# Node stages of a four-layer graph network on tiles of 128 nodes with resident rows

## What was changed

Nodes now lie in 98 columns of 128 consecutive nodes (padded to 12,544), walked in fourteen windows of seven columns by unrolled loops. A node stage loads all of its rows into on-chip buffers that hold the whole stage, and GpSimd issues its gathers one behind the other straight from the index tile; in L2b the scatters of the attention keys follow after all gathers. In DRAM a window's transfer is now made of pieces of 512 bytes (one node) where it was 5,120 bytes (ten nodes). The normalised rows are written by ScalarE instead of VectorE, VectorE runs two updates ahead, and the products have PSUM banks of their own. The search compares twice per column instead of three times, with windows of seven of which ScalarE scans six; the first edge of a node comes from a matrix product instead of a trip through DRAM. One transfer ahead of the attention pass takes the new order, too.

```diff
-NP, NW, WB = 125, 100, 10
-NPAIR = NW // (2 * WB)
+NP, NW, WB = 128, 98, 7
+NWIN = NW // WB
+NPAIR = NWIN // 2
+NPAD = NP * NW
+N_TAIL = N - NP * (NW - 1)
...
-DVE_WINDOWS = 2
+DVE_WINDOWS = 1
...
-            nc.gpsimd.iota(node_id[:, :], pattern=[[1, NW]], base=0, channel_multiplier=NW,
+            nc.gpsimd.iota(node_id[:, :], pattern=[[NP, NW]], base=0, channel_multiplier=1,
...
-                    for k, (half, op) in enumerate(((0, ALU.is_le), (0, ALU.is_equal), (1, ALU.is_le))):
-                        ins = nc.vector.tensor_scalar(found_junk[:, k, :], found[:, s, j, half * TE:(half + 1) * TE],
-                                                      node_id[:, w], 0.0, op, ALU.add, accum_out=tally[:, k, w])
+                    for k in range(2):
+                        ins = nc.vector.tensor_scalar(found_junk[:, k, :], found[:, s, j, k * TE:(k + 1) * TE],
+                                                      node_id[:, w], 0.0, ALU.is_le, ALU.add, accum_out=tally[:, k, w])
...
-            sp.wait_ge(c["dve_setup"].sem, c["dve_setup"].at(1))
-            sp.dma_start(edge_before[1:NP + 1, :], edge_end[:, NW - 1:NW], allow_slow_non_contiguous=True
-                         ).then_inc(setup_dma.sem, 16)
-            sp.wait_ge(setup_dma.sem, setup_dma.at(32))
-            sp.dma_start(first_edge[:, 0:1], edge_before[0:NP, :], allow_slow_non_contiguous=True
-                         ).then_inc(setup_dma.sem, 16)
-            sp.wait_ge(setup_dma.sem, setup_dma.at(48))
...
-    def nodes(t):
-        return t.rearrange("(p w) f -> p w f", p=NP)
+    def columns(k):
+        return slice(k * WB, (k + 1) * WB)
+
+    def node_rows(t, k):
+        return t[k * WB * NP:(k + 1) * WB * NP, :].rearrange("(w p) f -> p w f", p=NP)
...
-                load(0, 0)
-                load(0, 1)
-                with sp.Fori(0, NPAIR - 1) as i:
-                    for s in range(2):
-                        store(i, s)
-
-                        sp.wait_ge(c["batch_done"].sem, c["batch_done"].at(2 * i + s + 1))
-                        load(i + 1, s)
-                store(NPAIR - 1, 0)
-                store(NPAIR - 1, 1)
+                if messages:
+                    sp.wait_ge(c["dve_setup"].sem, c["dve_setup"].at(1))
+                for k in range(NWIN):
+                    load_nodes(sp, rows_in[:, columns(k), :], source, k, nodes_in[k].sem)
...
-                with pool.Fori(0, NPAIR) as i:
-                    for s in range(2):
-
-                        pool.wait_ge(idx_ready[s].sem, idx_ready[s].at(i + 1))
+                for k in range(NWIN):
+                    if messages:
+                        pool.wait_ge(c["table_out"].sem, c["table_out"].at(k + 1))
+                    for w in range(k * WB, (k + 1) * WB):
...
+        RING = 3
+        xb = sb(kind + "_xb", [NP, NW, F], at=buf)
+        agg = sb(kind + "_agg", [NP, NW if has_agg else RING * WB, wide], at=buf)
+        res = sb(kind + "_res", [NP, RING, WB, F], at=buf)
...
+                for k in range(NWIN):
+                    load_nodes(sp, xb[:, columns(k), :], x_in, k, nodes_in[k].sem)
+                    if k < 2 and kind == "L0":
+                        load_parts(k)
+                    if k < 2 and has_own:
+                        load_own(k)
+                for k in range(NWIN):
+                    if kind == "L0" and k + 2 < NWIN:
+
+                        sp.wait_ge(c["agg_scaled"].sem, c["agg_scaled"].at(k + 1))
+                        load_parts(k + 2)
+                    if has_own and k + 2 < NWIN:
+
+                        sp.wait_ge(c["agg_scaled"].sem, c["agg_scaled"].at(k + 1))
+                        load_own(k + 2)
+                    if has_table and k:
+                        sp.wait_ge(c["table_out"].sem, c["table_out"].at(k))
+                        store_nodes(sp, tab_out, k - 1, tab[:, (k - 1) % 2, :, :], tab_stored[(k - 1) % 2].sem)
+                    sp.wait_ge(c["normed"].sem, c["normed"].at(k + 1))
+                    store_nodes(sp, x_out, k, nx[:, k % 2, :, :], stored[k % 2].sem)
...
-                    def gather(i, s):
-
-                        pool.wait_ge(idx_ready[s].sem, idx_ready[s].at(i + 1))
-                        pool.sem_inc(pause.sem, 1)
-                        for j in range(WB):
-                            nc.gpsimd.indirect_dma_start(
-                                agg[:, s, j, :], None, run_rows,
-                                bass.IndirectOffsetOnAxis(ap=row_buf[:, s, j:j + 1], axis=0)
-                            ).then_inc(gathered[s].sem, 16)
-
-                    def scatter_kd(i, s):
-
-                        pool.wait_ge(idx_ready[2 + s].sem, idx_ready[2 + s].at(i + 1))
-                        pool.sem_inc(pause.sem, 1)
-                        for j in range(WB):
-                            nc.gpsimd.indirect_dma_start(
-                                kd_edge, bass.IndirectOffsetOnAxis(ap=spot_buf[:, s, j:j + 1], axis=0),
-                                kd_buf[:, s, j, :], None).then_inc(gathered[2 + s].sem, 16)
-
-                    if kind != "L2b":
-                        with pool.Fori(0, NPAIR) as i:
-                            gather(i, 0)
-                            gather(i, 1)
-                    else:
-
-                        for i in range(2):
-                            gather(i, 0)
-                            gather(i, 1)
-                        with pool.Fori(2, NPAIR) as i:
-                            for s in range(2):
-                                gather(i, s)
-                                scatter_kd(i - 2, s)
-                        for i in range(NPAIR - 2, NPAIR):
-                            scatter_kd(i, 0)
-                            scatter_kd(i, 1)
-                        for s in range(2):
-                            pool.wait_ge(gathered[2 + s].sem, gathered[2 + s].at(16 * WB * NPAIR))
+                    for w in range(NW):
+                        nc.gpsimd.indirect_dma_start(agg[:, w, :], None, run_rows,
+                                                     bass.IndirectOffsetOnAxis(ap=node_row[:, w:w + 1], axis=0)
+                                                     ).then_inc(rows_in_sem[w // WB].sem, 16)
+                    if kind == "L2b":
+                        for w in range(NW):
+                            if w % WB == 0:
+                                pool.wait_ge(c["table_out"].sem, c["table_out"].at(w // WB + 1))
+                            nc.gpsimd.indirect_dma_start(kd_edge, bass.IndirectOffsetOnAxis(ap=spot[:, w:w + 1], axis=0),
+                                                         kd_node[:, w, :], None).then_inc(gathered[2].sem, 16)
+                        pool.wait_ge(gathered[2].sem, gathered[2].at(16 * NW))
...
+                        update(k + 1)
+                    act.wait_ge(c["variance"].sem, c["variance"].at(k + 1))
+                    nc.scalar.activation(std[:, k % 2, :], mv[:, :, 1], ACT.Sqrt, bias=eps_ln[:, :]).then_inc(c["deviation"].sem, 1)
+                    act.wait_ge(c["scaled"].sem, c["scaled"].at(k + 1))
+                    act.wait_ge(stored[k % 2].sem, stored[k % 2].at(16 * (k // 2)))
+                    for j in range(WB):
+                        ins = nc.scalar.activation(nx[:, k % 2, j, :], res[:, k % RING, j, :], ACT.Identity,
+                                                   bias=drift[:, k % 2, j:j + 1], scale=std[:, k % 2, j:j + 1])
+                    ins.then_inc(c["normed"].sem, 1)
...
+                        ch.link(nc.vector.tensor_tensor(now, now, xb[:, columns(k), :], ALU.add))
                     for j in range(WB):
-                        ins = nc.vector.bn_stats(stats[:, j, :], res[:, s, j, :])
+                        ins = nc.vector.bn_stats(stats[:, j, :], now[:, j, :])
                     ch.link(ins)
-                    dve.sem_inc(pause.sem, 1)
                     for j in range(WB):
                         ins = nc.vector.bn_aggr(mv[:, j, :], stats[:, j, :])
                     ins.then_inc(c["variance"].sem, 1)
...
-                    dve.wait_ge(c["deviation"].sem, c["deviation"].at(n + 1))
-
-                    dve.wait_ge(stored[s].sem, stored[s].at(16 * i))
-                    ch.link(nc.vector.reciprocal(std[:, :], std[:, :]))
-                    for j in range(WB):
-                        ins = nc.vector.tensor_scalar(nx[:, s, j, :], res[:, s, j, :], mv[:, j, 0:1], std[:, j:j + 1],
-                                                      ALU.subtract, ALU.mult)
-                    ins.then_inc(c["normed"].sem, 1)
+                    if k and has_table:
+                        table(k - 1)
+                    dve.wait_ge(c["variance"].sem, c["variance"].at(k + 1))
+                    dve.wait_ge(c["deviation"].sem, c["deviation"].at(k + 1))
+                    ch.link(nc.vector.reciprocal(std[:, k % 2, :], std[:, k % 2, :]))
```

(227 more changed lines are left out.)

493 lines of the change are left out of this document (202 added, 291 removed).

## What the kernel has to compute

```python
def step(x, y): return layernorm(x + y)          # (v - mean) / sqrt(var + 1e-5) per node
# L0: y = gelu(bn([x, mean over edges of gelu(bn(x[dst]) @ W1 + b1)]) @ W2 + b2), grouped by src
# L1: ef = (relu(edge_attr @ We1 + be1) @ We2 + be2) * sigmoid(w * Wt + bt)
#     y = x + segment_sum(relu([x[src], ef] @ Wn1 + bn1) @ Wn2 + bn2, dst)
# L2: two graph convolutions with dinv[src] * dinv[dst], self loops, relu, and x inside the last relu
# L3: y = segment_sum(softmax over the edges of dst of (leaky score) * v[src], dst) @ Wout + bout
x = step(x, L0(x)); x = step(x, L1(x)); x = step(x, L2(x)); x = step(x, L3(x))
```

## The kernel as it stood

| | us or share |
|---|---|
| median of three runs | 13387.71 (13376.58 to 13388.66) |
| span of the profiled execution | 13377.1 |
| GpSimd (POOL) busy | 9508.1 (71%) |
| TensorE busy | 5440.8 (41%) |
| VectorE (DVE) busy | 4749.7 (36%) |
| ScalarE (ACT) busy | 2793.9 (21%) |

### Profiler output for the unedited kernel

The page is one execution under the profiler, slowest core; times in us unless marked ns, Lnnn a source line. Parts: engine busy times, 40 slices in busy tenths (PEclk is TensorE's granted clock), DMA queues, the critical chain, the costliest instruction groups (busy, mean ns, idle before and its releaser), DMA issues. The chain is left out here.

```text
span 13377.1 us, 137598 instructions
## 1 busy us (share of the span) xinstructions
PE 5440.8 (41%) x30584; PEld 4351.2 (33%) x30584; DVE 4749.7 (36%) x17649; ACT 2793.9 (21%) x4944; POOL 9508.1 (71%) x8658
## 2 busy tenths in 40 slices
PE   0333333333249999974222322232322223333333
PEld 0223233333235555544222222222222222322222
DVE  5233333333246555544111111211111344444445
ACT  4111111111125444431111110011111002222221
POOL 4688888888517777766777776677777657777774
PEclk6666666666669999986666665666666556666665
DMA  4555555555434444443333333333333323333332
GB/s 130 104 70 70 70 70 70 70 70 69 81 114 139 130 134 134 131 116 107 102 105 102 105 102 96 95 105 102 105 102 105 99 82 109 109 108 111 109 105 70
DMA packets 1084637, 1339.69 MB, mean 100 GB/s; under 512 B 421635, under 2 KB 892898, under 8 KB 1034398
## 3 DMA queue, kind: packets, MB, share of 16 engines
q0 software_dynamic: 485344, 579.87, 23.1%
q1 hardware_dynamic: 451982, 689.85, 14.7%
q10 hardware_dynamic: 147248, 69.27, 2.1%
HBM read 711.48 MB, written 626.02 MB: 100 GB/s over the span
## 5 line engine op out<-in xcount | busy, mean ns | idle before, releaser
L1263 POOL DMA_INDIRECT E_got<-table,idx_buf x3136 | 2966.1, 946 | 1084.0 <-issue 975.0
L1507 POOL DMA_INDIRECT acc<-to_add,idx_buf x1568 | 2521.4, 1608 | 499.0 <-issue 289.0
L1291 PE MATMUL ps<-E_got,E_onehot 128*128 128x128 f32 x6272 | 1172.4, 373 | 2837.4 <-DMA E_got<-table,idx_buf 2837.4
L1699 POOL DMA_INDIRECT m_got<-table,idx x1568 | 1483.6, 946 | 876.7 <-issue 474.2
L1291 PEld LDWEIGHTS ps<-E_got,E_onehot 128*128 128x128 f32 x6272 | 1136.0, 285 | 2873.8 <-issue 2873.8
L2024 POOL DMA_INDIRECT a_got<-table,idx_buf x1568 | 1579.4, 1007 | 571.8 <-issue 512.7
L1304 ACT ACTIVATE E_sums<-ps 128x512 f32<-128x512 f32 x784 | 468.0, 597 | 3552.0 <-PE ps L1291 3552.0
L1273 DVE COPY idx_buf<-src_T 128x16 int32 x196 | 40.7, 208 | 3192.7 <-PE ps L1291 3177.0
L1442 PE MATMUL ps<-same,s_onehot 128*128 128x128 bf16 x1568 | 235.0, 304 | 1534.2 <-ACT counts L1471 1533.3
L2109 PE MATMUL ps<-a_msg,a_onehot 128*128 128x136 f32 x3136 | 610.5, 369 | 456.3 <-DVE a_msg L2074 408.6
L2109 PEld LDWEIGHTS ps<-a_msg,a_onehot 128*128 128x128 f32 x3136 | 563.9, 268 | 500.7 <-issue 426.5
(11 more groups left out here) (370 smaller groups left out, 10760.1 us busy)
## 6 DMA issues: line engine op xcount, KB each, us to landing
runs<-E_sums SPq DMA_DIRECT2D x196, 1024.0 KB
runs<-a_sums SPq DMA_DIRECT2D x98, 1088.0 KB
runs<-m_sums SPq DMA_DIRECT2D x98, 1024.0 KB
rows_in<-by_run ACTq DMA_DIRECT2D x800, 64.0 KB
rows_in<-by_run SPq DMA_DIRECT2D x784, 64.0 KB
E_got<-table,idx_buf POOLq DMA_INDIRECT x3136
ea<-edge_attr SPq DMA_DIRECT2D x97, 512.0 KB
L_parts<-acc SPq DMA_DIRECT2D x40, 644.5 KB
```

Source lines behind the costliest of these rows:

```text
L1263: nc.gpsimd.indirect_dma_start(got[:, s, t, :], None, tab_in, bass.IndirectOffsetOnAxis(ap=idx_buf[:, s, t:t + 1], axis=0)).then_inc(gathe ...
L1291: ins = nc.tensor.matmul(b[:, (t % 4) * F:(t % 4 + 1) * F], onehot[:, s, t, :], got[:, s, t, :], start=True, stop=True)
L1507: nc.gpsimd.indirect_dma_start(acc[k], bass.IndirectOffsetOnAxis(ap=idx_buf[:, s, t:t + 1], axis=0), to_add[:, s, t, :], None, compute_op= ...
L1699: nc.gpsimd.indirect_dma_start(got[:, v, t, :], None, tab_in, bass.IndirectOffsetOnAxis(ap=idx4[:, v, t:t + 1], axis=0)).then_inc(gathered ...
```

## Timing with the edit

Run time went down by 3.0%.

The changed kernel took 12985.06 us (12970.31 to 13000.52, four runs) where the kernel before, beside it, took 13383.85: a ratio of 0.9704, 95% interval 0.969 to 0.9717, 399 us less. The forecast was 12,960 us, range 12,840 to 13,080.

What follows compares the result with a forecast made beforehand. It took L0 to be bound by its transfers and the other node stages by GpSimd's indirect transfers and waits between windows. Savings 90 + 240 + 65 + 35 - 15 = 415 us from 13,388; forecast 12,960 us, range 12,840 to 13,080.

Steps and rivals of the forecast that it cites:

- L0 is bound by its transfers: L0: 45.8 MB at the clears' 192 GB/s plus 15 us to fill, against about 345 us now; 90 us saved.
- The other stages wait on indirect transfers: L0 messages, L1, L2a, L3: GpSimd transfers at 1.27 us issued back to back, 597 us against about 837; 240 saved.
- A stage ends 25 us after its gathers' 124: Each of those four stages: 98 x 1.27 = 124 us of transfers plus 25 us of head and tail.
- L2b saves 65 us: L2b, two indirect transfers per column: 196 x 1.27 + 15 = 264 us against about 330; 65 us saved.
- the kd_rows store gives 15 back: kd_rows store: going from 1,600-byte to 16-byte pieces loses 15 us, an estimate.
- The search saves 35 us: Search: drops 104 compares of 343 ns, but ScalarE's scans of 1,571 ns rise from 80 to 84; about 35 us saved.
- The strongest way to be slower: 512-byte pieces cost about 100 ns of an engine each; L0 takes 560 us, kernel near 13,550; slower had chance 0.05.

## Review

### Why the time came out as forecast, and which steps missed

The main cause of the 399 us is one number in the change: 128 partitions where there were 125. The kernel before with only that changed took 13,065 us, 319 us less; the changed kernel with only its plain transfers cut into 125 and 3 partitions took 13,418 us, 34 us more than the kernel before. The number acts in two places.

- Plain transfers. In L0 the kernel before moved 46 MB at 132 GB/s, flat, with 0.30 of the 16 DMA engines' time in use. The kernel before with 128 partitions moved 189 GB/s over the stage at a share of 0.54, the changed kernel 188 at 0.72, with up to 318 in slices of 4 us. In the changed kernel L0 took 257 us; with its plain transfers cut into 126 and 2 partitions 283, into 125 and 3 partitions 506. The Trainium skill, "DMA: Bandwidth & Descriptors", section "Why a DMA increments its semaphore by 16 and not by 1", states that a transfer runs on the largest number of engines up to 16 that divides the outermost size on both sides. By that rule 125 gives 5 engines, 126 gives 14 and 128 gives 16; the traces agree in the share (5 of 16 is 0.31, and 0.30 was measured with 125) and in the time of 126 against 125, though they do not name the engines.
- Indirect transfers. A gather of 125 rows took GpSimd 1,191 to 1,210 ns (medians), one of 128 rows 944 to 946; a scatter 1,178 to 1,190 against 958 to 983. The search's gathers showed it with no other change to them. With the indirect transfers of the node stages back on 125 rows, the last three rows of each column left out, the changed kernel took 140 us more.

Step by step:

- **L0 is bound by its transfers, and 128 partitions free it: right, the size too small.** The forecast set 253 us (46 MB at 192 GB/s, the rate of clears that ran 3,200 us earlier, and 15 to fill) against 345 before, and saved 90. Up to the issue of its last store the stage took 367 us before and 227 after; with the start of the next pass, 399 and 257: 143 saved. So both times were off, the one before by 22 us, the new one by 26. The clears were no ceiling: L0 now has slices of 290 to 318 GB/s. VectorE's wait for the accumulators is at most 1.9 us from the fourth window on, which leaves the pace to the work of the engines: VectorE is busy for 151 us of the stage, ScalarE for 135.
- **The other stages wait on indirect transfers, whose price stays 1.27 us, and gain by not waiting for a buffer and an index copy: wrong in most of the cause, too large in the sum.** The 1.27 was busy time alone, slow transfers included; each transfer also had 0.3 us of issue between it and the next, so one came every 1.49 to 1.52 us (medians). With 128 rows one came every 1.25 to 1.29, and the gathers or scatters of a stage took 126 to 131 us where 124 was forecast: two errors that cancelled, by luck. Of the 240 us forecast for L0 messages, L1, L2a and L3, 174 came (17, 53, 63, 42), and 128 partitions alone give 116 of them (14, 43, 39, 20). With each window's gathers held until the window two before was used, L1, L2a and L3 stayed within 2 us, and L2b lost 31; so the wait for a buffer is not the rest in these three. No run put back the index copies by themselves: what they cost is part of the 58 us that stay open.
- **A stage ends 25 us after its gathers' 124: right for L2a only.** L2a took 147 us against 149; L0 messages took 158, L1 178 and L3 184. In L1 and L3 the windows go round a loop of VectorE, TensorE and ScalarE of 9 to 12 us. In L3 a turn took 11.86 us, in which 2.8 us of normalisation and two function loads of 1.28 us stand; with the exponential replaced by a copy, which does away with the loads, a turn took 9.56 us and L3 158.5. That is where part of the expected gain went: gathers of L3 end 59 us earlier than before (188 to 129 us), the stage 42. For L1 no run tests the loop; its rows, over 110 us, show VectorE waiting for TensorE (24.5 us) and ScalarE (13.7 us). The fourteen products of a window took 3.35 us at a granted clock of 0.50 (1.2 GHz) and 1.83 us at 1.00 (2.4 GHz), and both levels came up in turn, with the same products in every window:

```profile
L1164 DVE TENSOR_TENSOR L_tab<-ps,dinv 128x896 f32<-128x896 f32 x11 | 12.0, 1091 | 24.5 <-PE ps L1011 24.5
...
L1151 DVE RECIPROCAL L_std<-L_std 128x7 f32<-128x7 f32 x11 | 2.2, 201 | 13.7 <-ACT L_std L1054 13.7
```

```profile
5881.91 3.35 PE L1011 MATMUL ps<-w_gcn_W,L_turned 128*128 128x128 f32 x14 [1.01 <-ACT L_turned L1063]
...
5893.30 1.83 PE L1011 MATMUL ps<-w_gcn_W,L_turned 128*128 128x128 f32 x14 [1.01 <-ACT L_turned L1063]
```

- **L2b saves 65 us, the kd_rows store gives 15 back: both too small, the difference nearly right.** From the first gather to the last scatter L2b went from 333 to 260 us, 73 saved. The store into 16-byte pieces and the loads behind it took 44 us instead of 15, so 29 were lost; the 15 forecast had no row behind it. In that stretch the DMA engines are full and move 59 GB/s, 13,822 of 17,057 packets being under 512 bytes; no run puts the store back alone:

```profile
GB/s 49 168 288 340 266 44 24 6 10 9 6 5 12 8 6 7 10 8 7 6 12 17 18 13 7 4 3 55 75 64 60 69 89 89 176 192 124 11 0 23
...
q1 hardware_dynamic: 17057, 1.90, 139.0%
```

- **The search saves 35 us: 25 came** (395.3 to 370.0, the clears included), and 18 of them come with 128 partitions alone.
- **The strongest way to be slower, 512-byte pieces at 100 ns each: it did not come with 128 partitions.** L0's 95,999 packets took 71.1% of the time of 16 engines in 256 us, 30 ns each. Small pieces still took more engine time: a share of 0.72 for 188 GB/s, where the kernel before with 128 partitions moved 189 GB/s in pieces of 5,120 bytes with 0.54. At 125 partitions the danger was real: with the plain transfers cut into 125 and 3 partitions the pieces of 512 bytes moved 95 GB/s in L0, where pieces of 5,120 bytes had moved 122 in the kernel before, and the kernel was no faster than before.

The sum of 415 us forecast (from 13,388 it gives 12,973, and 12,960 was said) met 397 measured between the two traces, and in part by luck: L0's surplus of 53 paid for most of the 66 that the four stages lacked, search and L2b fell 16 short, a pass that the change does not touch gave 28, and the others took 18. What stays open is how much the windows of seven, the order of updates, the indices without a copy and the normalisation on ScalarE give one by one; together with the gathers back to back they are the 80 us between 13,065 and 12,985.

### What to carry to other kernels

When a stage's rate is flat and its DMA share sits at a fraction of one, as 0.30 here, look at the partition count of its transfers before their size or order: going from 125 to 128 partitions was worth 319 of 399 us, with no other change. Take the period from one issue to the next as an indirect transfer's price, not its busy time, and measure it at the row count that will be used: here it was 1.5 us for 125 rows and 1.25 to 1.29 for 128. Once transfers no longer pace a stage, follow the chain of waits for the loop between engines that does, and keep function loads of ScalarE and long work of one engine out of it.

### What the runs showed that was not expected

- An indirect transfer of 125 rows costs GpSimd more than one of 128: 1,191 against 944 ns in L2a, 1,210 against 946 in the search. The traces show it in every stage; what GpSimd does in that time they don't show, and no other row count was run.
- The scatter pass over the edges, 1,568 accumulating transfers of 128 rows whose instructions did not change, took 2,999 and 3,008 us in the two programs whose scatters just ahead of it had 125 rows, and 2,969 to 2,976 us in the six whose scatters had 128. It is 28 of the 397 us, and its cause is open.
